# Epsilon of every layer norm folded into VectorE's aggregate as a third triple of statistics

**Profile.** How to read it: one execution, slowest core, us unless ns; L and a number is a source line. 1 busy time by engine, 2 the same in 40 slices (tenths; PEclk the granted TensorE clock), 3 DMA queues, 4 the chain that set the end, 5 groups by cost and what they waited for, 6 DMA issues and landing times.

```text
span 270.9 us, 4039 instructions; the slowest of 8 cores (268.8 to 270.9 us)
## 1 busy us (share of the span) xinstructions
PE 252.1 (93%) x1437; PEld 212.7 (79%) x1437; DVE 180.8 (67%) x404; ACT 122.1 (45%) x214; POOL 97.6 (36%) x134
## 2 busy tenths in 40 slices
PE   7799897999999999999979999999999797999990
PEld 5688457888888888888868888898788366988990
DVE  2799976988989864427884533379744876563654
ACT  1498832465455434232512427453345521563412
POOL 2158456776776850006670005304200344100002
PEclk9799999999999999999999999999999999999997
DMA  5944300233230023000000084000000000000002
GB/s 126 253 148 120 116 0 2 60 107 97 87 92 27 2 64 129 2 0 0 2 0 0 1 269 175 1 2 0 0 0 2 0 0 1 2 0 2 0 0 79
DMA packets 8467, 13.36 MB, mean 49 GB/s; under 512 B 1376, under 2 KB 7536, under 8 KB 8192
## 3 DMA queue, kind: packets, MB, share of 16 engines
q1 hardware_dynamic: 8448, 13.11, 16.4%
HBM read 12.58 MB, written 0.52 MB: 48 GB/s over the span
## 4 chain that ended last, share of the span: by engine, by line
PE 76%; DVE 10%; issue 4%; ACT 4%; POOL 2%; DMA 2%; SPq 0%; DVEq 0%; POOLq 0%; ACTq 0%
PE ps L336 23%; PE ps L338 22%; PE ps L337 22%; PE ps L352 3%; PE ps L346 2%; DMA x<-x_in 2%; DVE xn L901 2%; DVE xl L909 1%; PE ps L597 1%; ACT qT L739 1%; PE ps L491 1%; DVE ps L986 1%; POOL frstd L1324 1%; ACT xh L671 1%; DVE hsum L1168 1%
## 5 line engine op out<-in xcount | busy, mean ns | idle before, releaser
L336 PE MATMUL ps<-xl,wfh 128*128 128x512 f32 (+1 forms) x136 | 52.6, 387 | 2.9 <-DVE hid L1059 1.5
L338 PE MATMUL ps<-xh,wfl 128*128 128x512 f32 (+1 forms) x136 | 52.0, 382 | 0.0
L337 PE MATMUL ps<-xh,wfh 128*128 128x512 f32 (+1 forms) x136 | 51.7, 380 | 0.0
L758 ACT ACTIVATE hh<-hid 128x512 fp32r<-128x512 f32 x32 | 20.2, 632 | 49.3 <-DVE hid L1059 49.3
L1065 DVE TENSOR_TENSOR hl<-hid,hh 128x512 fp32r<-128x512 f32 x32 | 29.6, 926 | 15.5 <-ACT hh L758 15.5
L336 PE MATMUL ps<-wfl,hh 128*128 128x256 f32 x128 | 36.2, 283 | 0.0
L337 PE MATMUL ps<-wfh,hh 128*128 128x256 f32 x128 | 36.2, 283 | 0.0
L338 PE MATMUL ps<-wfh,hl 128*128 128x256 f32 x128 | 36.2, 283 | 0.0
L1379 POOL TENSOR_TENSOR weight<-code,sc 128x384 f32<-128x384 fp8e4 x32 | 32.2, 1027 | 8.9 <-DVE code L961 8.9
L1059 DVE TENSOR_TENSOR hid<-hid,ps 128x512 f32<-128x512 f32 x32 | 21.7, 677 | 20.0 <-PE ps L338 12.7
L336 PEld LDWEIGHTS ps<-xl,wfh 128*128 128x128 f32 x136 | 25.6, 189 | 7.5 <-DVE hid L1059 1.7
(11 more groups left out here) (188 smaller groups left out, 551.6 us busy)
## 6 DMA issues: line engine op xcount, KB each, us to landing
pk<-packed SPq DMA_DIRECT2D x16, 192.0 KB, 2.4
sc<-scales SPq DMA_DIRECT2D x16, 192.0 KB
w1raw<-w SPq DMA_DIRECT2D x1, 1408.0 KB, 8.1
w2raw<-w SPq DMA_DIRECT2D x1, 1408.0 KB, 12.3
x<-x_in SPq DMA_DIRECT2D x4, 256.0 KB, 6.5
wcraw<-wl SPq DMA_DIRECT2D x1, 1024.0 KB, 6.5
waraw<-wqkv SPq DMA_DIRECT2D x3, 256.0 KB, 6.6
out<-x SPq DMA_DIRECT2D x2, 256.0 KB, 2.9
```

What stands on the lines that cost most here:

```text
L336: pe.matmul(dst, ah, bl, start=start and k == 0, stop=False, skip_group_check=not group_check)
L337: pe.matmul(dst, ah, bh, start=False, stop=False, skip_group_check=not group_check)
L338: last = pe.matmul(dst, al, bh, start=False, stop=stop and k == n - 1, skip_group_check=not group_check)
L758: act.activation(hh[n % SLOTS][:], hid[par][:], ACT.Copy).then_inc(S["hid_hi"], 1)
```

**Starting point.**

| what | value |
|---|---|
| time, median of 3 runs | 273.15 us |
| profiled execution: its own time / its span on the slowest core | 272.7 us / 270.9 us |
| spans of the 8 cores | 268.8 to 270.9 us |
| busy: PE / DVE / ACT / POOL | 252.1 / 180.8 / 122.1 / 97.6 us |
| chain that ended last: PE / DVE / issue / ACT / POOL | 76 / 10 / 4 / 4 / 2% |
| GpSimd's additions of eps: L1322 x14, L1335 x12 | 4.2 us, 2.6 us |
| GpSimd's powers: L1324 x14, L1337 x12 | 10.1 us, 8.6 us |
| aggregates: L892 x28, L924 x20 | 3.5 us, 2.5 us; 165 ns each |
| VectorE idle for `frstd` (L901), at 9.20, 16.85, 39.88 and 223.71 us | 0.61, 0.29, 0.37, 0.59 us |
| VectorE idle for `urstd` (L933), in all | 0.4 us, in two places |

**Task.**

```python
def _layernorm(x, axis=-1, eps=1e-05):
    m = jnp.mean(x, axis=axis, keepdims=True)
    v = jnp.var(x, axis=axis, keepdims=True)
    return (x - m) / jnp.sqrt(v + eps)

x = L0_attn_x
x = x + _layernorm(_L0_attn_ref(_layernorm(x), L0_attn_W, L0_attn_b))      # column-normalized q, k, v
x = x + _layernorm(_L0_ffn_ref(_layernorm(x), ...))                        # 4-bit weights, gated MLP of 2048
x = x + _layernorm(_L1_attn_ref(_layernorm(x), Wq, Wk, Wv, Wu, Wo))        # linear attention, 16 heads
x = x + _layernorm(_L1_ffn_ref(_layernorm(x), ...))                        # 8 experts of 176, top 2
```

**Patch.** The tiles of statistics grow from 6 to 9 numbers: the two triples (count, mean, count times variance) that `bn_stats` writes, and a third one written once at the start by GpSimd: 0, 0, eps times 256. The aggregate then yields the variance with eps already in it, and GpSimd's `tensor_scalar` with its hand-over goes from every norm. The norms of the second sub-layer's update have another eps, so they get their own tile `mstats`. The first two aggregates wait for the six clears.

```diff
-        fstats, top = place("fstats", [P, 2, PT, 6], F32, top)
+        fstats, top = place("fstats", [P, 2, PT, 9], F32, top)
-        ustats, top = place("ustats", [P, 2, PT, 6], F32, top)
+        ustats, top = place("ustats", [P, 2, PT, 9], F32, top)
+        mstats, top = place("mstats", [P, 2, PT, 9], F32, top)
...
+        def update_stats_of(U):
+            return (mstats if UB <= U < UC else ustats)[:, U % 2]
...
-                    last = dve.bn_stats(fstats[:, s, t, :], x[:, p * PT + t, :])
+                    last = dve.bn_stats(fstats[:, s, t, 0:6], x[:, p * PT + t, :])
                 last.then_inc(S["f_stats"], 1)
                 dve.wait_ge(S["f_stats"], F + 1)
                 if F >= 2:
                     dve.wait_ge(S["f_xn"], F - 1)
+                else:
+                    dve.wait_ge(S["eps_ready"], 6)
                 for t in range(PT):
                     last = dve.bn_aggr(fmv[:, s, t, :], fstats[:, s, t, :])
...
-                    last = dve.bn_stats(ustats[:, s, t, :], update_source(U)[:, t, :])
+                    last = dve.bn_stats(update_stats_of(U)[:, t, 0:6], update_source(U)[:, t, :])
...
-                    last = dve.bn_aggr(umv[:, s, t, :], ustats[:, s, t, :])
+                    last = dve.bn_aggr(umv[:, s, t, :], update_stats_of(U)[:, t, :])
...
-                pool.tensor_scalar(fvar[:, s], fmv[:, s, :, 1], EPS, None, ALU.add).then_inc(S["f_var"], 1)
-                pool.wait_ge(S["f_var"], F + 1)
-                pool.tensor_tensor(frstd[:, s], fvar[:, s], neghalf[:, 0:PT], ALU.pow).then_inc(S["f_rstd"], 1)
+                pool.tensor_tensor(frstd[:, s], fmv[:, s, :, 1], neghalf[:, 0:PT], ALU.pow).then_inc(S["f_rstd"], 1)
...
-                pool.tensor_scalar(uvar[:, s], umv[:, s, :, 1], eps, None, ALU.add).then_inc(S["u_var"], 1)
-                pool.wait_ge(S["u_var"], U + 1)
-                pool.tensor_tensor(urstd[:, s], uvar[:, s], neghalf[:, 0:PT], ALU.pow).then_inc(S["u_rstd"], 1)
+                pool.tensor_tensor(urstd[:, s], umv[:, s, :, 1], neghalf[:, 0:PT], ALU.pow).then_inc(S["u_rstd"], 1)
...
+            for t, eps in ((fstats, EPS), (ustats, EPS), (mstats, EPS / FP8_UNIT ** 4)):
+                pool.memset(t[:, :, :, 6:8], 0.0).then_inc(S["eps_ready"], 1)
+                pool.memset(t[:, :, :, 8:9], eps * D).then_inc(S["eps_ready"], 1)
```

More of the change, by code:

```diff
@@ L83, in build_program @@
         mask, top = place("mask", [P, P], F32, top)
-        fstats, top = place("fstats", [P, 2, PT, 6], F32, top)
+        fstats, top = place("fstats", [P, 2, PT, 9], F32, top)
         fmv, top = place("fmv", [P, 2, PT, 2], F32, top)
-        fvar, top = place("fvar", [P, 2, PT], F32, top)
         frstd, top = place("frstd", [P, 2, PT], F32, top)
-        ustats, top = place("ustats", [P, 2, PT, 6], F32, top)
+        ustats, top = place("ustats", [P, 2, PT, 9], F32, top)
+        mstats, top = place("mstats", [P, 2, PT, 9], F32, top)
         umv, top = place("umv", [P, 2, PT, 2], F32, top)
-        uvar, top = place("uvar", [P, 2, PT], F32, top)
         urstd, top = place("urstd", [P, 2, PT], F32, top)
@@ L237, in build_program @@
                  "idle_ready half_ready wa_hi wa_lo "
-                 "f_stats f_mv f_var f_rstd f_xn f_turned f_hi f_lo "
-                 "u_turned u_stats u_mv u_var u_rstd u_shift u_off u_added x_shifted end_mean end_centred end_added "
+                 "eps_ready f_stats f_mv f_rstd f_xn f_turned f_hi f_lo "
+                 "u_turned u_stats u_mv u_rstd u_shift u_off u_added x_shifted end_mean end_centred end_added "
                  "proj k_copied k_done v_done q_done dq_pack dq_f dq_code dq_w dq_hi dq_lo dq_lo_v col_tot col_rn col_rnkq col_c scaled scaled_act "
@@ L1281, in end_stats @@
                 dve.wait_ge(S["e_down"], MC + p)
-                ins = dve.bn_stats(ustats[:, p, t, :], update_source(UD + p)[:, t, :])
+                ins = dve.bn_stats(ustats[:, p, t, 0:6], update_source(UD + p)[:, t, :])
                 if t == PT - 1:
@@ L1329, in update_rstd @@
                 s = U % 2
-                eps = EPS / FP8_UNIT ** 4 if UB <= U < UC else EPS
                 pool.wait_ge(S["u_mv"], U + 1)
```

**Estimate beforehand.** The prediction took TensorE to bound the kernel nearly everywhere, norms counting only at seams between sub-layers. Its terms, 0.6 + 0.3 + 0.15 less 0.05, gave 1.0 us gained: 272.15 us, range 271.5 to 273.1 us.

**Effect.** Change in run time: -0.53%.

The changed kernel takes 272.01 us (median of 5 runs) against 273.15 us. One of its five runs, 297.23 us, was a slow one, in which six of the eight cores ran at a lower granted clock, so the ratio compares fast runs with fast runs alone: 0.9947 (95% interval 0.9935 to 0.9960), that is 1.1 to 1.8 us less. The four others took 271.56 to 272.19 us, 271.85 us in the median. The forecast was 272.15 us. The profiled execution took 272.01 us, with spans of 267.0 to 270.2 us on the eight cores.

The account below looks back on a forecast made before the run.

Parts of the forecast that it names:

- The sign: Whole kernel: faster with chance 0.70, the same 0.19, slower 0.11.
- the main cause: All 26 norms: 0.22 us and a 0.08 us hand-over go from each, 7.8 us in all, counting only where somebody waits.
- Two additions in series before the fourth sub-layer: Before the fourth sub-layer: two additions on GpSimd go, so VectorE's whole 0.59 us wait goes; 0.6 us gained.
- A long subtraction that starts sooner: Second sub-layer: GpSimd's 4.62 us subtraction and VectorE's behind it start and end 0.30 us earlier; 0.3 us gained.
- The strongest way to slower: Second sub-layer: a further multiply held behind GpSimd's long operation, TensorE's 1.50 us gap grows about 2 us, 274.4 us; slower 0.11.
- The seam between the first and second sub-layer: Between these sub-layers: VectorE gains some 0.5 us, but ten fillers end at 40.70 us regardless; nothing gained.
- The start: At the start: VectorE's 0.29 us wait at 16.85 us is on the chain, ScalarE close behind; 0.1 to 0.2 us.
- The end: At the end: ScalarE's mean subtraction, not the power, releases the last update; nothing gained.
- The nine-number aggregates: In 52 aggregates: a third triple costs some nanoseconds each on the path; 0.05 us lost.

**Why the prediction was right, and where it was not.**

The forecast was 1.0 us less, 272.15 us; measured were 272.01 us, and by the ratio of the runs 1.1 to 1.8 us less (0.9947, 0.9935 to 0.9960). The sign and the main cause were right: GpSimd's addition of 0.22 us with a hand-over of 0.08 us stood in series where VectorE, and through it TensorE, waited between and within sub-layers. The start phase varies from core to core, so times are counted from its end, which is VectorE's last small operation ahead of the first update's norm, to the last instruction. With all additions put back (as additions of 0.0) and all else as in the changed kernel, this time went from 233.69 us back to 234.88 us, of 235.16 us before. So 1.19 us are the additions, out of 26 times 0.30 us, or 7.8 us, that were taken off GpSimd; for the rest nobody had waited. A norm saved a little more than the forecast's 0.30 us, namely 0.32 us, because the power also went from 714 to 697 ns, and back to 715 ns with the additions; why is open.

**Two additions in series before the fourth sub-layer, 0.6 us: right, 0.54 us.** The forecast read it from VectorE's wait of 0.59 us for the power and TensorE's of 0.76 us before the transposes. The wait of 0.59 us went whole, and TensorE's fell to 0.24 us. With only the additions there put back, the stretch from the update's statistics to the transposes was 6.51 us, against 5.98 us with the change and 6.50 us before.

**A long subtraction that starts sooner, 0.3 us: right, 0.32 us.** GpSimd's 4.62 us subtraction starts when the last power is done, and VectorE's subtraction of two SBUF tiles, which comes behind it, ends only some 0.55 us after GpSimd's does: it took 4.98 us before and 4.64 us after, for an operation of 0.69 us elsewhere. With the additions ahead of it alone put back, it was 4.97 us and TensorE's work behind it came 0.32 us later. The Trainium skill's page SBUF — State Buffer, section SBUF: two separate sides, says that an operation of VectorE with two SBUF inputs and one of GpSimd that reads SBUF take turns on a port pair, each for its whole length; the trace agrees, with 4.98 us for 0.69 us. The strongest way to slower, a further operation of VectorE caught behind the long one, did not come about: the order of operations there is the same before and after.

**The seam between the first and second sub-layer, nothing: wrong, 0.27 us.** This is the step of the forecast that failed. Ten fillers, matmuls on a constant tile, stand there in TensorE's queue ahead of the transposes. The forecast took the end of the ten fillers from their row, 36.24 + 4.46 = 40.70 us, beside transposes at 40.77 us, and concluded that fillers held them. But in the changed kernel the transposes start 4.30 us after the first filler, back to back with the tenth, so the row's last 0.16 us overlap what follows. In the kernel before the fillers were therefore through at some 40.54 us (36.24 + 4.30, an estimate), and VectorE's normalization, which had waited 0.37 us for the power and ended at 40.62 us, released the transposes. From the end of the start phase to the transposes it was 7.77 us before, 7.54 us after and 7.81 us with all additions put back. With the change the fillers end last, which caps what more could be had: with two fillers fewer (one call) the transposes came another 0.36 us sooner. It did not pay, since TensorE's clock then fell to 1.2 GHz for 3.4 us on four of the eight cores: there the rest of the kernel was 1.26 us longer, on the other four 0.35 us shorter.

**The start, 0.1 to 0.2 us: there, but not in the time.** Of the cores with 3.4 us at 1.2 GHz, those of all kernels with the additions at the start took a median of 24.16 us from the first transposes to the end of the start phase (21 cores), those without 23.81 us (24 cores): 0.35 us, or 0.30 us by the means. Over all cores the means are 23.94 us (40) and 23.87 us (32), because more of those without the additions had such a stretch at 1.2 GHz: 28 of 32 against 24 of 40. Cores of one execution are not independent, so whether the change brings this about is open. With the additions put back at the start alone the ratio to the kernel before was 0.9941 (0.9923 to 0.9959), no slower than with none. The ratio of the changed kernel itself, some 1.45 us, is what the 1.47 us behind the start give alone. In the profiled execution the span fell by only some 0.7 us, from 270.9 to 270.2 us: the slowest core had 6.8 us at 1.2 GHz and came out of the start 0.5 us later than that of before, and it waited 0.3 us longer behind its last computation. The Trainium skill's page TensorE: Matmul & The Clock Gate, section What's actually happening, says that the same kernel comes out differently from run to run here; the eight cores of one execution already do, with 0, 3.4 or 6.8 us at the lower clock.

**The end, nothing: right.** From TensorE's last matmul to the last instruction it was 3.88 us before and 3.91 us after: the last update waits for ScalarE, which subtracts the mean, and not for the power.

**The nine-number aggregates, 0.05 us: too small, up to 0.15 us.** An aggregate went from 165 to 174 ns. The kernel before with its tiles moved to their new place had 234.72 us behind the start, the changed kernel with all additions put back 234.88 us; that the difference of 0.15 us is mainly the aggregates is likely, but not shown, since the six clears and an addition that writes in place came with them.

**What the forecast did not have: the tiles moved, 0.44 us.** The larger tiles of statistics push all later ones up by 224 bytes per partition. The kernel before with that move and nothing else had 234.72 us behind the start instead of 235.16 us. In part it is seen in a row of 36 matmuls of 256 columns behind the first seam, which took 4.08 us instead of 4.22 us, at the same granted clock of 2.4 GHz. A move by 32 bytes gave 0.40 us, but in other places, with 4.27 us for those matmuls. What rule of the addresses is at work was not found; that a start at a multiple of 64 bytes makes these matmuls fast is refuted, since 32 and 224 bytes differ by three times 64. The Trainium skill's page SBUF — State Buffer, section Operand start alignment, says of addresses only what is legal, and that its runs timed nothing.

The sum behind the start: -0.54 - 0.36 - 0.27, with 0.02 us in between (the additions, -1.19), +0.15 (what came with the aggregates), -0.44 (place) gives -1.48 us, of -1.47 us measured. Here 0.36 us stand for everything from the first seam up to the long subtraction, of which 0.32 us are its own.

The forecast total was right partly by luck. The first seam (0.27 us) and the place (0.44 us) came on top, while the start gave nothing in the time, the aggregates cost 0.10 us more, and the two main terms together differed by less than 0.1 us. Without the place of the tiles, which the forecast did not have, about 1.0 us would have been left. And 272.01 us flatters it: the median without the run of 297.23 us is 271.85 us, and by the ratio the forecast's 1.0 us lies just below the 1.1 to 1.8 us measured.

**What to carry to other kernels.**

When a small operation is taken off a side engine at many places, only the waits that end on it count, and two in series at one seam count twice: here 1.19 us of 7.8 us. Before concluding that fillers hide a gain, compare the start of what follows with the spacing of the fillers and not with their modelled end, and before taking one away, look at the granted clock on all cores. When a change alters the size of any tile, run the old kernel with the new addresses as well, or a gain of the place is taken for one of the idea.

**What the runs showed of the hardware.**

- The pace of fp32 matmuls depends a little on where tiles lie in SBUF. Same instructions, same granted clock: 235.16 us, 234.77 us (tiles moved by 32 bytes) and 234.72 us (by 224 bytes) for the same stretch. One core in eight of the kernel moved by 224 bytes, and two of the kernel with all additions back, had 4.24 us instead of 4.08 us for the 36 matmuls of 256 columns, so the place alone does not fix the pace; why is open.
- With ten fillers, matmuls of 0.43 us, between the first and the second sub-layer TensorE stayed at 2.4 GHz there on every core of the eight kernels that had them (0 of 64 fell). With eight, 4 of 8 cores fell to 1.2 GHz for 3.4 us; ahead of the fall TensorE had been idle for 0.34 us and for 1.41 us (core 2).
- An aggregate of statistics takes a third triple with count 0 and adds its third number, divided by the count of 256, to the variance, for 9 ns (174 instead of 165 ns).
- GpSimd's power of 128x2 numbers took 697 ns when it read VectorE's variances directly, and 714 to 715 ns behind an addition on GpSimd; which of the two differences, the tile read or the instruction ahead, does it is open.
